# Three transformer layers on one core: the stages' first and last groups of work are woven into each other

### What is the reference?

```
x: 32 sequences of 128 tokens x 144 channels; c: one condition row of 144 each
shift, scale, gate (attention and MLP) = silu(c) @ W_ada + b_ada        # each layer its own
for layer in 0, 1, 2:
    h = layernorm(x) * (1 + scale_a) + shift_a          # layer 2: learned weight and bias too
    x = x + gate_a * (softmax(q k^T / 3) v @ W_o + b_o)     # 16 heads of width 9, q k v = h @ W_qkv + b
    h = layernorm(x) * (1 + scale_m) + shift_m
    layers 0, 2:  x = x + gate_m * (gelu(h @ W1 + b1) @ W2 + b2)          # hidden width 576
    layer 1:      x = x + gate_m * (top 2 of 4 such experts, weighted by a softmax of their logits)
P is 144 x 64; Q from its QR; A skew-symmetric 64 x 64 from c; the result rotates x by expm(A) in Q's plane
```

### Which lines change?

The MLP's first group is normalised, turned and modulated in attention's pair loop as pairs 16 and 17, and its `first` runs inside pair step 16 (`pair(NP, first, turn_rows)`). The next attention's first pair is normalised, turned and multiplied inside the MLP's last group. The statistics come in halves of 16 sequences (`deviations`): the first half goes through the middle of the stage before, the second comes later, in pair step 1 of attention and after pair step 17 for the MLP. Their reciprocal root is a bit guess and three Newton steps on DVE, in place of a square root on ACT, a reciprocal and one Newton step. The MLP's weights are split in quarters in pair steps 2 to 6, the high part by ACT, and the next attention's in the MLP's group 2. Buffers and PSUM banks are rearranged for this, the skew products move to before the MLP's last groups of layer 0, and the MLP's loops are unrolled. The core of the diff:

```diff
-                V.tensor_copy(Mhi[:, 0:n], wr)
-                V.tensor_copy(MW3[0:S3, 0:n], wr3).then_inc(m_split, 2)
-                dve.wait_ge(m_split, 4 * l + 2)
-                V.tensor_tensor(Mlo[:, 0:n], wr, Mhi[:, 0:n].bitcast(F32), ALU.subtract)
-                V.scalar_tensor_tensor(MW3[0:S3, 0:n], MW3[0:S3, 0:n].bitcast(F32), K[0:S3, K_MW:K_MW + 1], wr3,
-                                       ALU.mult, ALU.add).then_inc(m_split, 2)
-
-            def variance(l, mlp, part=0, lo=0, hi=NB):
-
-                r, at = rstd_part(l, mlp, part), slice(lo, hi)
-                dve.wait_ge(s_st0, hi) if l + mlp == 0 else dve.wait_ge(res_done, n_batch(l, mlp))
+                at = slice(q * n // 4, (q + 1) * n // 4)
+                dve.wait_ge(m_cast, 2 * (4 * l + q + 1))
+                V.tensor_tensor(Mlo[:, at], wr[:, at], Mhi[:, at].bitcast(F32), ALU.subtract).then_inc(m_split, 1)
+                V.scalar_tensor_tensor(MW3[0:S3, at], MW3[0:S3, at].bitcast(F32), K[0:S3, K_MW:K_MW + 1], wr3[:, at],
+                                       ALU.mult, ALU.add).then_inc(m_split, 1)
+
+            def deviations(l, mlp, part):
...
+                dve.wait_ge(s_var, 3 * r + 2)
+                V.scalar_tensor_tensor(var[:, at], rtmp[:, 0, at], 0.25, var[:, at], ALU.mult, ALU.add).then_inc(s_var, 1)
+                dve.wait_ge(s_var, 3 * r + 3)
+                bits = var[:, at].bitcast(mybir.dt.int32)
+                V.tensor_scalar(rtmp[:, 1, at].bitcast(mybir.dt.int32), bits, -0.5, float(RSQRT_BITS), ALU.mult, ALU.add)
+                V.tensor_scalar(var[:, at], var[:, at], -0.5, None, ALU.mult).then_inc(s_ln, 1)
+                for k in range(3):
+                    y, new = rtmp[:, 1, at], rstd[:, at] if k == 2 else rtmp[:, 1, at]
+                    dve.wait_ge(s_ln, 10 * r + 3 * k + 1)
+                    V.tensor_tensor(rtmp[:, 2, at], y, y, ALU.mult).then_inc(s_ln, 1)
+                    dve.wait_ge(s_ln, 10 * r + 3 * k + 2)
+                    V.tensor_tensor(rtmp[:, 2, at], rtmp[:, 2, at], var[:, at], ALU.mult).then_inc(s_ln, 1)
+                    dve.wait_ge(s_ln, 10 * r + 3 * k + 3)
+                    V.scalar_tensor_tensor(new, rtmp[:, 2, at], 1.5, y, ALU.add, ALU.mult).then_inc(s_ln, 1)
+                dve.wait_ge(s_ln, 10 * r + 10)
...
-                        expert_sums(m, e, range(MT), False)
-                        if e in (1, 2):
...
-
-                    static = isinstance(m, int)
-                    if not static or m + 2 < NM:
+                    expert_sums(m, 0, range(MT))
...
-                    out = not static or m > 0
-                    if out:
-                        gr_out = gr if par else gr - 1
-                        expert_sums(m - 1, 0, range(2), False, 1 - par, gr_out)
-                    if not static or m + 1 < NM:
+                    if m == 2:
+                        qkv_split(l + 1)
+                    if m == 5:
+                        deviations(l + 1, 0, 0)
+                    expert_sums(m, 1, range(MT))
+                    bias_sums(m, 1)
+                    if not last:
+                        expert_sums(m, 2, range(MT))
+                        bias_sums(m, 2)
+                        return
+                    constant_parts()
+                    next_second(0)
+                    normalise(2, 2)
+                    normalise(3, 3)
+                    expert_sums(m, 2, range(1))
+                    next_stack(NP * (l + 1), 0, 0)
+                    expert_sums(m, 2, range(1, 3))
+                    next_stack(NP * (l + 1), 0, 1)
+                    expert_sums(m, 2, range(3, 4))
+                    bias_sums(m, 2)
+                    next_stack(NP * (l + 1), 0, 2)
+                    expert_sums(m, NE - 1, range(MT))
+                    mlp_out(m, par, m // 2)
...
+                def dense_step(m, par):
+
+                    gr_out = (m - 1) // 2
+                    if m + 2 < NM:
+                        mlp_rows(m + 2, par)
+                    if m == 7 and nxt:
+                        normalise(0, 0)
+                        normalise(1, 1)
+                    if m:
+                        expert_sums(m - 1, 0, range(1 if m == NM and nxt else 2), 1 - par, gr_out)
...
+                    if m == NM and nxt:
+                        next_stack(NP * (l + 1), 0, 2)
+                        expert_sums(m - 1, 0, range(1, 2), 1 - par, gr_out)
...
+                    if m == 2 and nxt:
+                        qkv_split(l + 1)
+                    if m == 5 and nxt:
+                        deviations(l + 1, 0, 0)
+                    if m == 7 and nxt:
+                        next_stack(NP * (l + 1), 0, 0)
+                        next_stack(NP * (l + 1), 0, 1)
...
+                for i in range(NP):
+                    pair(i)
+                    if l == 0 and i == 0:
+                        columns_rest()
+                    if i == 1:
+                        deviations(l, 0, 1)
+                    if i in (3, 4, 5, 6):
+                        mlp_split(l, i - 3)
+                    if i == 11:
+                        deviations(l, 1, 0)
+                pair(NP)
+                rows(1, 1)
+                if l != 1:
...
+                pair(NP + 1)
+                deviations(l, 1, 1)
...
+            def mlp_cast(l, q):
+                n = WM[l]
+                wr, wr3 = raw(n)
+                at = slice(q * n // 4, (q + 1) * n // 4)
+                act.wait_ge(ld_wm, 112 * (l + 1))
+                S.activation(Mhi[:, at], wr[:, at], ACT.Copy).then_inc(m_cast, 1)
+                S.activation(MW3[0:S3, at], wr3[:, at], ACT.Copy).then_inc(m_cast, 1)
 
...
@@ -976,25 +1017,30 @@
                         qk_high(4 * pn + 4)
                     if at(1):
                         exps(o - 2, o % 2, 0)
+                        if gelus:
+                            gelus(0, 0, 0, range(1))
                         oT_copy(e - 2, e % 2)
+                        if gelus:
+                            gelus(0, 0, 0, range(1, 2))
...
+                def pair(i, first=None, turn_rows=None):
...
+                    if first:
+                        pe.wait_ge(m_split, 8 * (l + 1))
+                        pe.wait_ge(h_ready, n_h(l, 0) + NL)
+                        first(0, 0, 0, 0)
...
+                    if first:
+                        first(0, 0, 0, 1)
...
+                    if first:
+                        first(0, 0, 0, 2)
...
+                    if first:
+                        first(0, 0, 0, 3)
                     if at(1):
                         out_back(o - 2, o % 2)
+                    if first:
+                        first(0, 0, 0, 4)
+                        turn_rows(1, 1)
...
+                def mlp_step(m, par):
+                    if m:
+                        pe.wait_ge(h_ready, n_h(l, 1) + m + 1)
+                        first(m, par, 0)
                     router(m, par)
-                    if more:
+                    if 0 < m < NM - 1:
                         turn_rows(m + 1, 1 - par)
...
-                        second(m, par, e - 1)
+                    first(m, par, 1)
+                    second(m, par, 0)
+                    if m + 1 == NM:
+                        next_turn(0, 0)
+                    first(m, par, 2)
+                    second(m, par, 1)
+                    first(m, par, 3)
+                    if m + 1 < NM:
+                        second(m, par, 2)
+                        return
+                    next_product(0, 0, 0)
+                    second(m, par, 2, 0)
+                    next_product(0, 0, 1)
+                    second(m, par, 2, 1)
+                    second(m, par, 2, 2)
+                    next_product(0, 0, 2)
+                    second(m, par, 2, 3)
+                    next_turn(1, 1)
+                    next_product(0, 0, 3)
+                    second(m, par, NE - 1)
 
...
+                    if m == NM and nxt:
+                        next_product(0, 0, 0)
+                        next_product(0, 0, 1)
                     for k in range(FT):
-                        if not static or m < NM:
+                        if 0 < m < NM:
                             first(m, par, 0, k)
-                        if k < MT and (not static or m > 0):
+                        if m + 1 == NM and k == 0 and nxt:
+                            next_turn(0, 0)
+                        if k < MT and m > 0:
                             second(m - 1, 1 - par, 0, k)
...
+                    if i == 0:
+                        pe.wait_ge(va_set, 2 + l // 2)
+                        wait(pe, gelu_done, n_f1(l))
+                    if i == 1:
+                        pe.wait_ge(ld_wp, 160 * (l + 1))
+                        wait(pe, acc_done, n_unit(l) * MT)
+                    pair(i)
+                    if l == 0 and i == 0:
+                        pe.wait_ge(s_crow, LAYERS)
```

(137 more changed lines are left out.)

348 lines of the change are left out of this document (153 added, 195 removed).

### Where does the old version spend its time?

The page is one execution under the profiler, slowest core; times in us unless marked ns, Lnnn a source line. Parts: engine busy times, 40 slices in busy tenths (PEclk is TensorE's granted clock), DMA queues, the critical chain, the costliest instruction groups (busy, mean ns, idle before and its releaser), DMA issues.

```text
span 1583.1 us, 38362 instructions
## 1 busy us (share of the span) xinstructions
PE 1369.3 (86%) x14090; PEld 1136.4 (72%) x14090; DVE 1044.1 (66%) x2556; ACT 753.7 (48%) x1491; POOL 830.0 (52%) x2444
## 2 busy tenths in 40 slices
PE   3899999499499999769999999859999976976598
PEld 2788887388378888648888888748888855865545
DVE  7699998554489999834444444558999964537511
ACT  2467766365267776533333333226676744620011
POOL 4566666666566666666666777777777300000000
PEclk9699999699699999969999999959999977987755
DMA  5222222412411111120111222233334100110001
GB/s 137 37 17 18 17 18 18 103 21 35 112 9 17 16 17 18 13 43 5 12 12 12 17 17 18 21 27 19 23 24 24 18 15 8 30 29 2 1 23 38
DMA packets 50672, 41.89 MB, mean 26 GB/s; under 512 B 8916, under 2 KB 46215, under 8 KB 50026
## 3 DMA queue, kind: packets, MB, share of 16 engines
q0 software_dynamic: 4224, 7.45, 12.0%
q1 hardware_dynamic: 45491, 29.91, 8.7%
q10 hardware_dynamic: 780, 2.17, 0.4%
HBM read 29.14 MB, written 2.99 MB: 20 GB/s over the span
## 4 chain that ended last, share of the span: by engine, by line
PE 81%; DVE 12%; issue 3%; ACT 3%; DMA 1%; SPq 0%; DVEq 0%; ACTq 0%
PE PS L1131 17%; PE PS L1354 14%; PE PSA L1131 12%; PE PS L1210 7%; PE PSA L1188 7%; PE PS L1224 3%; PE PS L1232 3%; PE PS L1242 2%; PE PS L1243 2%; DVE BIG L832 1%; PE PS L1237 1%; PE PSA L1409 1%; PE PS L1467 1%; PE PS L1449 1%; PE PS L1457 1%
## 5 line engine op out<-in xcount | busy, mean ns | idle before, releaser
L1354 PE MATMUL PS<-w,BIG 128*128 128x144 f32 (+1 forms) x1920 | 253.7, 287 | 14.3 <-DVE BIG L679 9.3
L1354 PEld LDWEIGHTS PS<-w,BIG 128*128 128x128 f32 (+1 forms) x1920 | 248.1, 191 | 23.9 <-DVE BIG L679 10.8
L1024 ACT ACTIVATE BIG<-PSA 128x512 f32<-128x512 f32 (+1 forms) x224 | 131.8, 595 | 276.0 <-PE PSA L1131 276.0
L943 ACT ACTIVATE BIG<-PSB 128x1024 f32<-128x1024 f32 x192 | 196.6, 1024 | 110.8 <-PE PSB L1195 110.3
L503 DVE TENSOR_REDUCE BIG<-PSA 128x8 f32<-128x1024 f32 x192 | 234.1, 1219 | 21.2 <-PE PSA L1188 18.1
L938 ACT ACTIVATE qkhi<-PS 128x512 fp32r<-128x512 f32 x192 | 114.6, 597 | 102.6 <-PE PS L1131 95.4
L1131 PE MATMUL PS<-hhi,Ahi 128*128 128x256 f32 x384 | 132.6, 345 | 25.1 <-DVE h L439 16.0
L1188 PE MATMUL PSA<-KK,Q 32*128 32x128 f32 x1536 | 130.8, 288 | 5.3 <-DVE BIG L503 2.2
L1188 PEld LDWEIGHTS PSA<-KK,Q 32*128 32x128 f32 x1536 | 103.5, 190 | 40.3 <-issue 20.7
L1195 PE MATMUL PSB<-Q,KK 32*128 32x128 f32 x1536 | 129.8, 287 | 1.4 <-ACT BIG L943 1.4
L1210 PE MATMUL PS<-BIG 128*32 128x128 f32 x3072 | 126.0, 283 | 5.1 <-ACT BIG L943 3.7
(11 more groups left out here) (271 smaller groups left out, 3752.8 us busy)
## 6 DMA issues: line engine op xcount, KB each, us to landing
gate<-gates SPq DMA_DIRECT2D x96, 72.0 KB, 2.9
mgate<-gates SPq DMA_DIRECT2D x96, 72.0 KB, 2.7
X<-in_x SPq DMA_DIRECT2D x4, 576.0 KB, 14.2
out<-X SPq DMA_DIRECT2D x8, 288.0 KB, 2.4
BIG<-in_skew_w SPq DMA_DIRECT2D x2, 1024.0 KB
w<-in_w SPq DMA_DIRECT2D x1, 1440.0 KB, 11.1
BIG<-in_wqkv SPq DMA_DIRECT2D x2, 584.0 KB
BIG<-in_wm SPq DMA_DIRECT2D x1, 1154.0 KB
```

The lines of the kernel that those rows point to most:

```text
L943: S.activation(PT[:, u % 2, a, :], PSB[:, :], ACT.Exp, scale=float(HD) ** -0.5).then_inc(exp_done, 1)
L1024: S.activation(hm[0:rows, slot, :], PS[(par * FTOT[l] + j) % 2][0:rows, :], gelu).then_inc(gelu_done, 1)
L1354: last = mm(o, hm[0:rows, slot, s * 128:(s + 1) * 128], w2[0:rows, FT * e + k, :], start=(k == 0), stop=(k == FT - 1))
```

### How fast was the old version?

| | before |
|---|---|
| time, median of 3 (lowest to highest) | 1589.84 us (1576.81 to 1591.78) |
| time of the profiled execution | 1585.02 us |
| span of the profiled execution | 1583.1 us |
| PE busy | 1369.3 us, 86% of the span |
| DVE busy | 1044.1 us, 66% |
| ACT busy | 753.7 us, 48% |
| POOL busy | 830.0 us, 52%, none of it after the slice that ends at 1267 us |
| chain that ended last | PE 81%, DVE 12%, issue 3%, ACT 3% |
| TensorE clock granted, mean | 0.894 of full speed |

### Faster or slower?

New time over old: 0.9684, so faster.

| | before | changed |
|---|---|---|
| time, median (lowest to highest) | 1589.24 us (1576.81 to 1591.78) | 1536.33 us (1533.89 to 1538.61) |
| ratio, 95% interval | | 0.9684 [0.9654, 0.9713] |
| span of the profiled execution | 1583.1 us | 1534.7 us |
| TensorE clock granted, mean | 0.894 | 0.926 |

What follows compares the result with a forecast made beforehand. PE was taken to bound attention, with DVE close behind, and a serial DVE, ACT and PE chain the seams; 48 plus 73 us regained, less 20 for moved DVE work, saves 101: 1489 us, range 1452 to 1525.

Steps and rivals of the forecast that it cites:

- the three ends of attention: Ends of attention, 74 us lost: the last two pair steps stay a serial tail, so about 48 us come back.
- the two ends of an MLP: MLP ends: the next pair's products follow the last group without a pause; 58 us plus an estimated 15 come back.
- VectorE (DVE) work that moves into attention: Pair steps with 2.4 us of DVE free in 40: of 23 us of moved work, 20 lengthen attention.
- the five seams: Between stages: PE waits on one chain through DVE, ACT and PE; the five windows lose 132 us of full-speed work.
- one group's first matmul fills the tail: Attention's last two pair steps: only one group's first matmul fills the serial tail; about 48 of 74 us return.
- I take all 58, and an estimated 15 more from the half-clock stretches beside those windows: Two MLP ends: all 58 us lost in the windows return, plus 15 from slow-clock stretches beside them.
- 3 us each: Attention's pair steps: six sets of statistics, some 16 dependent steps at about 0.20 us, cost DVE 3 us per set.
- the 5 that were forecast: Layer 1's attention: two weight-split passes moved into pair steps cost DVE about 2.6 us each.
- DVE might become the limit in all 48 pair steps: Attention: DVE's in-order queue makes PE wait some 2.5 us per step, seams give 100: about 1610 us; slower given 0.03.

### Why the forecast had the direction and missed the size

The forecast saved 101 us: 48 at the three ends of attention and 73 at the two ends of an MLP, less 20 for VectorE (DVE) work that moves into attention. The profiled executions differ by 48: the ends of attention gave 61, the ends of the MLPs 38, and attention grew by 51. So two terms failed, the ends of the MLPs by 35 us and attention's growth by 31, and the ends of attention were put 13 us too low. The largest piece of the shortfall that an experiment gives back is the statistics as blocks in attention: with their operations issued one at a time the kernel took 1495.5 us and not 1536.3.

**That the kernel gets faster because TensorE idles at the five seams: right.** The stretches between the stages shrank by 121.6 us (143.3 to 82.1 at the ends of attention, 70.4 to 10.0 at the ends of the MLPs), and PE is busy for 27 to 36 of 40 us around the seams, where it had been for 16 to 24. The main cause of the measured gain is that the MLP's first group is prepared (normalised, turned, modulated, split) during attention's last pair steps and no longer as a chain of its own behind them: with that preparation and the first matmul behind it put back, the kernel took 1565.8 us, which is 29.5 of the 53 us. The first matmul alone, put back, cost nothing (1535.2 us), so it is the preparation. That the next attention's first pair is worked on inside the MLP's last group is worth some 9 us (1545.3 us without it). If these parts add, some 14 of the 53 us remain for the rest of the change, the earlier weights' split and statistics among it, less what these cost in the loop; that rest was not taken apart further.

**That the ends of attention give 48 us: right in mechanism, too low.** They gave 61.2. The forecast's picture of it, that one group's first matmul fills the tail, was wrong: that matmul's place changed the time by 1.1 us.

**That the ends of the MLPs give 73 us: wrong, they gave 37.6.** The forecast had counted 58 us of TensorE's time as lost in two windows at these ends; the step that failed is "I take all 58, and an estimated 15 more from the half-clock stretches beside those windows". The gaps did go (60.4 us), but the MLPs' own stretches grew by 22.8 us: the next pair's products now lie there, with 4.0 us of skew products that used to follow, so that PE is busy for 16.0 us more in them, and it waits in them for 6.8 us more, for instance 1.6 us behind a q/k stacking. And the 15 us were not there: before, the clock was at 0.50 until 435 us and at 0.90 in the next 5 us, and likewise at 0.92 in the 5 us from 1070 us; only 3.4 us at 1023 us, ahead of the second window, lay at 0.50 as well. The 5.7 us by which layer 1's first pair step grew, at a clock of 0.53, stand in attention's growth. Moving the MLP's last sums behind the next attention's first row maximum gave 8 to 9 us back (1527.1 us with that alone), so DVE work in front of the first scores was a part of it, not the whole.

**That the moved DVE work costs 20 us in attention: wrong, attention grew by 50.8.** The step that failed priced a set of statistics by its own time, "3 us each". The set itself was sized well: it took 3.4 us. But as one block it stands on DVE in front of `max_row`, the addition of the row maxima for which PE waits, and so PE stopped for 2.9 to 3.3 us, which the forecast had covered, and then ran at 1.2 GHz for 3.4 to 13.7 us, which it had put at nothing. One set so cost 6.5 us on average, and six of them 38.7. The other 12 us of the growth are the layer 1 weight split (4.5 us) and that layer's first pair step (5.7 us), and 2 us in no one place. Over the three attentions PE was idle for 35.9 us instead of 16.1 and took 695.6 us instead of 664.5 for almost the same matmuls: 19.8 + 31.1 = 50.9 us, the whole growth. With the same operations spread over several pair steps the kernel got 41 us faster by the medians and 37 by the ratios to the kernel before, at almost the same DVE work, so the block and not the work is the price. The Trainium skill, in "TensorE: Matmul & The Clock Gate", section "Part 1: The HAM clock gate", gives this clock two states, half and full, and says that activity is what releases the lower one; this trace agrees: at the first set it granted 1.00 still during the stop, then 0.50 for 6.8 us in which PE was busy throughout, and 1.00 again after them. Layer 1's weight split, in quarters behind pair steps 3 to 6, cost 1.0 to 1.3 us each, 4.5 us, close to the 5 that were forecast.

**That DVE might become the limit in all 48 pair steps: it did not.** Steps without moved work behind them stayed at 14.1 to 14.8 us, but for each layer's first.

With the statistics spread and the MLP's last sums moved behind the first row maximum, both together, the kernel took 1487.4 us, 49 us less than the change. That this lies near the 1489 us forecast is partly luck: term by term the ends of attention gave 55 us there and not 48, the ends of the MLPs 46 and not 73, and attention grew by 10 and not by 20.

### What carries over to other kernels?

Where one engine is full and a second nearly so, price a moved piece of work not by its length but by what waits behind it: here a block of 3.4 us cost 6.5, and the same operations, issued one at a time between others, cost almost nothing (the pair steps concerned took 175.0 us together, against 174.2 before). A chain at a stage's end that is prepared earlier can be worth its own length and the clock around it (29.5 us at three ends here), while filling the gap with a few matmuls may be worth nothing (1.1 us); undo the parts one at a time before you credit them. The Trainium skill's "VectorE: DVE Perf Modes", section "The DRAIN you can't avoid", says that the pipe is flushed after every operation, that a semaphore between two cost nothing extra in its measurement, and that a next operation which is not held starts earlier. This trace bears out the last: of the statistics' operations of 24 columns, neighbours without a wait between them followed one another at 0.08 to 0.16 us, and those that wait for the one before by a semaphore at 0.20 to 0.23 us. So a chain of dependent small operations costs by their number.

### What did the runs show that was not expected?

- A stop of TensorE of 2.96 us in a loop that was full on both sides was followed by 6.8 us at half the clock. Stops of 3.24 and 3.28 us were followed by 13.7 and by 3.4 us of it, so the length of the stop does not tell the length of the slow stretch. Over the six sets the stops were 18.4 us, about half of the 38.7 us that the sets cost.
- A block can cost as much in the loop as at the end that it left: statistics behind attention, where PE waits anyway, lengthened each end by 9 us, and in the loop the same set cost 7 to 8.5 us, so its move gained nothing (1565.8 us with it in the loop, 1559.3 us with it behind attention).
- Five matmul tiles that were moved into gaps of a waiting TensorE changed the time by 1.1 us, within the spread of the runs.
